# Four-stage transformer kernel on one core: the opening of cross attention moved into the routed network

**Profiler page.** The page is one execution under the profiler, slowest core; times in us unless marked ns, Lnnn a source line. Parts: engine busy times, 40 slices in busy tenths (PEclk is TensorE's granted clock), DMA queues, the critical chain, the costliest instruction groups (busy, mean ns, idle before and its releaser), DMA issues. The chain is left out here.

```text
span 2027.4 us, 25287 instructions
## 1 busy us (share of the span) xinstructions
PE 1866.6 (92%) x8708; PEld 1342.1 (66%) x8708; DVE 1319.0 (65%) x2725; ACT 989.6 (49%) x2084; POOL 854.9 (42%) x577
## 2 busy tenths in 40 slices
PE   5899879995895799999999999999899999999999
PEld 2444434452653577778878887887677777777776
DVE  7988998898413576777877877787543343334433
ACT  5888878895501455556555555555321212112121
POOL 0456666672001344545675576557213232223221
PEclk7999999997996799999999999999999999999999
DMA  5313131314503555565546554555101010000102
GB/s 171 119 53 95 51 85 47 94 55 179 205 0 123 153 161 153 153 172 146 149 133 198 142 152 139 177 166 185 53 16 32 16 32 16 31 16 16 32 0 83
DMA packets 84269, 202.95 MB, mean 100 GB/s; under 512 B 9648, under 2 KB 35504, under 8 KB 77360
## 3 DMA queue, kind: packets, MB, share of 16 engines
q1 hardware_dynamic: 81488, 192.61, 31.5%
q10 hardware_dynamic: 2656, 8.72, 1.2%
HBM read 119.77 MB, written 31.20 MB: 74 GB/s over the span
## 5 line engine op out<-in xcount | busy, mean ns | idle before, releaser
L1375 POOL TENSOR_SCALAR x_expo<-x_expo,x_rsums 128x512 f32<-128x512 f32 x256 | 401.5, 1574 | 340.7 <-DVE x_rsums L1646 339.1
L1539 ACT ACTIVATE x_expo<-x_score_ps,x_neg_max 128x512 f32<-128x512 f32 x256 | 176.5, 690 | 210.4 <-DVE x_neg_max L1641 210.3
L1897 POOL TENSOR_TENSOR f_z_low<-f_z,f_z_high 128x512 fp32r<-128x512 f32 x64 | 83.0, 1297 | 442.7 <-ACT f_z_high L2022 442.7
L2097 DVE SCALAR_TENSOR_TENSOR f_z<-f_up_ps,f_scale_now,f_silu 128x512 f32<-128x512 f32 x64 | 48.1, 751 | 308.1 <-PE f_up_ps L1946 308.0
L378 PEld LDWEIGHTS g_turn_ps<-ident,g_expo 128*128 128x128 f32 x1024 | 116.0, 145 | 161.7 <-DVE g_probs_t L585 124.0
L1720 DVE TENSOR_TENSOR x_probs_low<-x_turn_ps,x_probs_high 128x512 fp32r<-128x512 f32 x256 | 176.3, 689 | 56.5 <-ACT x_probs_high L1574 55.5
L476 ACT ACTIVATE g_expo<-g_expo,g_neg_max 128x512 f32<-128x512 f32 x256 | 182.7, 714 | 50.4 <-DVE g_neg_max L644 50.1
L378 PE MATMUL g_turn_ps<-ident,g_expo 128*128 128x128 f32 x1024 | 165.8, 289 | 35.5 <-DVE g_probs_t L585 31.2
L1476 PE MATMUL x_out_ps<-x_o_now,x_latent_high 128*128 128x512 f32 x512 | 193.1, 418 | 4.2 <-DVE x_res L1734 2.3
L1641 DVE TENSOR_REDUCE x_neg_max<-x_score_ps 128x1 f32<-128x512 f32 x256 | 169.6, 684 | 33.4 <-PE x_score_ps L1392 32.1
L585 DVE COPY g_probs_t<-g_turn_ps 128x512 f32<-128x512 f32 x256 | 174.6, 682 | 25.1 <-PE g_turn_ps L378 23.5
(11 more groups left out here) (246 smaller groups left out, 4118.3 us busy)
## 6 DMA issues: line engine op xcount, KB each, us to landing
x_k_stack<-x_made SPq DMA_DIRECT2D x128, 256.0 KB, 4.7
x_o_now<-o_split SPq DMA_DIRECT2D x24, 1024.0 KB, 4.8
g_neigh<-score_rows SPq DMA_DIRECT2D x64, 256.0 KB, 3.3
x_q_stack<-x_made SPq DMA_DIRECT2D x128, 128.0 KB, 2.4
x_w_now<-w_split SPq DMA_DIRECT2D x24, 640.0 KB, 4.2
o_split<-x_o_now SPq DMA_DIRECT2D x8, 1024.0 KB, 8.2
f_raw<-in_up_gate SPq DMA_DIRECT2D x16, 512.0 KB, 3.7
w_split<-x_w_now SPq DMA_DIRECT2D x8, 640.0 KB, 4.6
```

The lines of the kernel that those rows point to most:

```text
L1375: pool.tensor_scalar(expo[:, n % NE, :], expo[:, n % NE, :], rsums[:, n % 8:n % 8 + 1], None, ALU.mult).then_inc(probs_ready, 1)
L1539: act.activation(expo[:, n % NE, :], score_ps[n % 2][:, :], ACT.Exp, bias=neg_max[:, n % 8:n % 8 + 1], accum_out=sums[:, n % 8:n % 8 + 1]) ...
```

**Old kernel.**

- time, median of 3 runs: 2024.58 us
- the profiled execution, its own time: 2029.19 us
- its span in the profile: 2027.4 us
- TensorE (PE) busy: 1866.6 us, 92%
- VectorE (DVE) busy: 1319.0 us, 65%
- ScalarE (ACT) busy: 989.6 us, 49%
- GpSimd (POOL) busy: 854.9 us, 42%
- granted TensorE clock, mean: 0.968

**Task.**

```python
x = x + graph_attention(ctx_512, layernorm(x), ...)
x = x + routed_ffn(layernorm(x), ...)
x = x + cross_attention(layernorm(x), ctx_512, ...)
x = x + gated_ffn(layernorm(x), ...)

def routed_ffn(x, Wr, br, W1, b1, W2, b2):
    logits = (x @ Wr + br)[..., 0]
    weights, idx = top_k(logits, 64)                  # 64 of 512 rows of each batch
    out_l = gelu(x[idx] @ W1 + b1) @ W2 + b2
    return x.at[idx].add(softmax(weights)[..., None] * out_l)

def cross_attention(hidden_q, kv_c, Wq, w_kc_q, w_kc_kv, W_qr, W_kr, Wo):   # 16 heads
    q_big = einsum('bshk,hkq->bshq', (hidden_q @ Wq.T).reshape(b, s, H, K), w_kc_q)
    kv_rope = kv_c * cos + rotate_half(kv_c) * sin
    scores = einsum('bhsr,bhlr->bhsl', einsum('bshq,hqr->bhsr', q_big, W_qr),
                    einsum('bld,hdr->bhlr', kv_rope, W_kr))
    ctx_c = einsum('bhsl,bld->bhsd', softmax(scores), kv_rope)
    return einsum('bhsd,hkd->bshk', ctx_c, w_kc_kv).reshape(b, s, H * K) @ Wo.T
```

**Modification.** The buffers that cross attention uses first are made before the routed network, at addresses where buffers of the routed network lie whose last use is past by then (its comparison mask, scratch rows, one-hot tiles and the buffers of the down weights). Inside the routed network the queue of SyncE issues cross attention's first loads when the ranks are counted and the one-hot tiles turned; GpSimd rotates the first context; TensorE folds the weights of pairs 0 and 1 between the hidden and the output matmuls, into two banks that the scatter loop uses later; ScalarE and VectorE split them; VectorE takes the statistics of the first four tiles within the scatter loop, and ScalarE their root. Cross attention then starts with the first key product and four rows, each in a row buffer and a bank of its own (the score and turn banks), and its loop starts at step -4 in place of -10. The first keys are copied out ahead of the loop.

```diff
+class SharedRoom:
...
+    def load_first(self, sp, d):
+        sp.dma_start(self.latent_w[:, :, :], d["latent"]).then_inc(self.latent_loaded, 16)
+        for m in range(2):
+            sp.dma_start(self.wq[:, m, :, :], d["wq"][:, 2 * m:2 * m + 2, :]).then_inc(self.wq_loaded[m], 16)
+        sp.dma_start(self.kr_w[:, :, :].rearrange("p m c -> p (m c)").rearrange("p (h r) -> p h r", h=XH), d["wkr"]
+                     ).then_inc(self.table_loaded, 16)
+        for dst, src in ((self.kv_now[:, :], d["ctx_t"][0]), (self.swapped[0:XR, :], d["ctx_t"][0][XR:P]),
+                         (self.swapped[XR:P, :], d["ctx_t"][0][0:XR])):
+            sp.dma_start(dst, src).then_inc(self.context_loaded, 16)
+        for dst, src in ((self.cos_t[:, :], d["cos_t"]), (self.sin_t[:, :], d["sin_t"])):
+            sp.dma_start(dst, src).then_inc(self.table_loaded, 16)
+        for m in range(2):
+            sp.dma_start(self.kckv[:, m, :, :], d["kckv"][:, 2 * m:2 * m + 2, :]).then_inc(self.wo_loaded[m], 16)
+            sp.dma_start(self.wo_t[:, m, :, :], d["wo"][:, 2 * m:2 * m + 2, :]).then_inc(self.wo_loaded[m], 16)
+        for dst, src in ((self.hadamard[:, :], d["hadamard"]), (self.su_up[:, :], d["su_up"])):
+            sp.dma_start(dst, src).then_inc(self.small_loaded, 16)
+
+    def rope(self, pool, b):
+        pool.wait_ge(self.context_loaded, 48 * (b + 1))
+        pool.tensor_tensor(self.kv_now[:, :], self.kv_now[:, :], self.cos_t[:, :], ALU.mult).then_inc(self.rope_step, 1)
+        pool.tensor_tensor(self.swapped[:, :], self.swapped[:, :], self.sin_t[:, :], ALU.mult).then_inc(self.rope_step, 1)
+        pool.wait_ge(self.rope_step, 3 * b + 2)
+        pool.tensor_tensor(self.kv_now[:, :], self.kv_now[:, :], self.swapped[:, :], ALU.add).then_inc(self.rope_step, 1)
+
+    def flat_low(self, pool, b):
+        pool.wait_ge(self.flat_high, b + 1)
+        pool.tensor_tensor(self.kv_flat[1][:, :], self.kv_now[:, :], self.kv_flat[0][:, :].bitcast(F32),
+                           ALU.subtract).then_inc(self.flat_ready, 1)
+
+    def first_weights(self, pe, m, target):
+        pe.wait_ge(self.latent_loaded, 16)
+        pe.wait_ge(self.wq_loaded[m], 16)
+        for c in range(KD):
+            for a in range(2):
+                last = pe.matmul(target[:, c * P + a * XR:c * P + (a + 1) * XR], self.wq[:, m, a, c * P:(c + 1) * P],
+                                 self.latent_w[:, 2 * m + a, :], start=True, stop=True)
+        last.then_inc(self.side_filled, 1)
+
+    def first_highs(self, act, m, source):
+        if m == 0:
+            act.wait_ge(self.table_loaded, 48)
+        act.activation(self.w_now[:, m, 0, KD, :], self.kr_w[:, m, :], ACT.Copy).then_inc(self.kr_high, 1)
+        act.wait_ge(self.side_filled, m + 1)
+        act.activation(self.w_now[:, m, 0, 0:KD, :], source[:, :].rearrange("p (c k) -> p c k", c=KD), ACT.Copy
+                       ).then_inc(self.side_high, 1)
+
+    def first_lows(self, dve, m, source):
+        dve.wait_ge(self.kr_high, m + 1)
+        dve.tensor_tensor(self.w_now[:, m, 1, KD, :], self.kr_w[:, m, :], self.w_now[:, m, 0, KD, :].bitcast(F32),
+                          ALU.subtract).then_inc(self.kr_low, 1)
+        dve.wait_ge(self.side_high, m + 1)
+        dve.tensor_tensor(self.w_now[:, m, 1, 0:KD, :], source[:, :].rearrange("p (c k) -> p c k", c=KD),
+                          self.w_now[:, m, 0, 0:KD, :].bitcast(F32), ALU.subtract).then_inc(self.side_low, 1)
...
+        at = [shared.top - 1184]
+
+        def place(name, shape):
+            where = at[0]
+            at[0] += 4 * math.prod(shape[1:])
+            return nc.alloc_sbuf_tensor_at(name, shape, F32, offset=where)
...
+            sp.wait_ge(count_done, T)
+            sp.wait_ge(turned, 4)
+            shared.load_first(sp, cross)
+
+        @block.gpsimd
+        def _(pool):
+            pool.wait_ge(shared.table_loaded, 48)
+            shared.rope(pool, 0)
+            shared.flat_low(pool, 0)
...
+            pe.wait_ge(turn_copied, 4)
+            for m in range(2):
+                shared.first_weights(pe, m, early_ps[m])
...
-            pe.wait_ge(turn_copied, 4)
+            pe.wait_ge(shared.side_low, 2)
...
+                shared.first_highs(act, m, early_ps[m])
+            act.wait_ge(shared.rope_step, 3)
+            act.activation(shared.kv_flat[0][:, :], shared.kv_now[:, :], ACT.Copy).then_inc(shared.flat_high, 1)
+            act.wait_ge(shared.var_done, 1)
+            act.activation(shared.std[:, 0:NT], shared.std[:, 0:NT], ACT.Sqrt).then_inc(shared.std_done, 1)
...
+                shared.first_lows(dve, m, early_ps[m])
...
+                if 6 <= tile < 6 + 2 * NT and tile % 2 == 0:
+                    dve.wait_ge(x_updated, tile - 5)
+                    ahead = (tile - 6) // 2
+                    dve.bn_stats(next_stats[:, ahead, :], x_res[:, ahead, :]).then_inc(shared.own_stats, 1)
+                if tile == T - 2:
+                    dve.wait_ge(shared.own_stats, NT)
+                    for n in range(NT):
+                        last = dve.bn_aggr(shared.mean_var[:, n, :], next_stats[:, n, :])
+                    last.then_inc(shared.own_stats, 1)
+                    dve.wait_ge(shared.own_stats, NT + 1)
+                    dve.tensor_scalar(shared.std[:, 0:NT], shared.mean_var[:, 0:NT, 1], LN_EPS, None, ALU.add
+                                      ).then_inc(shared.var_done, 1)
...
-            FIRST, END = -10, STEPS + 7
+            FIRST, END = -4, STEPS + 7
+            ROUTED, BEFORE = -100, -50
...
+                if m == 0:
+                    return BEFORE
...
-                return GRAPH * b - 8 + t
+                return GRAPH * b - 8 + t if b else BEFORE + 1 + t
...
-                return 4 * m - 9
+                return 4 * m - 9 if m >= 2 else ROUTED + m
...
-                sp.dma_start(latent_w[:, :, :], d["latent"]).then_inc(latent_loaded, 16)
-                load_wq(0)
-                load_wo(0)
-                load_wq(1)
-                load_wo(1)
-                for dst, src in ((shared.hadamard[:, :], d["hadamard"]), (shared.su_up[:, :], d["su_up"])):
-                    sp.dma_start(dst, src).then_inc(shared.small_loaded, 16)
+                store_weights(0)
+                store_weights(1)
+                load_wq(2)
+                move_keys(0)
...
+                def first_turn(t):
+                    pe.wait_ge(y_ready, t + 1)
+                    for c in range(KD):
+                        last = pe.transpose(first_y_ps[t][:, c * P:(c + 1) * P], expo[:, t, c * P:(c + 1) * P], ident[:, :])
+                    last.then_inc(side_filled, 1)
...
+                side(side_of["keys", 0, 0], "keys", 0, 0)
+                for t in range(NT):
+                    first_turn(t)
...
+                        source = (side_ps if at else first_y_ps[t])[:, :].rearrange("p (c n) -> p c n", c=KD)
...
-                load_context(0)
-                for dst, src in ((cos_t[:, :], d["cos_t"]), (sin_t[:, :], d["sin_t"])):
-                    act.dma_start(dst, src).then_inc(table_loaded, 16)
-                act.dma_start(kr_w[:, :, :].rearrange("p m c -> p (m c)").rearrange("p (h r) -> p h r", h=XH), d["wkr"]
-                              ).then_inc(table_loaded, 16)
-                root(0, slice(0, NT))
+                side(side_of["keys", 0, 0], "keys", 0, 0)
+                for t in range(NT):
...
-                    dve.tensor_scalar(y_row[:, :], x_res[:, tile, :], mean_var[:, tile, 0:1], rstd[:, tile:tile + 1],
+                    dve.tensor_scalar(y_row[:, :] if b else expo[:, t, :], x_res[:, tile, :], mean_var[:, tile, 0:1], rstd[:, tile:tile + 1],
...
-                own_statistics(first)
-                variances(0, first)
                 inverse_roots(0, first)
+                normed(0, 0)
+                normed(0, 1)
+                side(side_of["keys", 0, 0], "keys", 0, 0)
+                normed(0, 2)
+                normed(0, 3)
+                for t in range(NT):
+                    side(side_of["y", 0, t], "y", 0, t)
                 for j in range(FIRST, END):
```

More of the change, by code:

```diff
@@ L715, in step, with __init__, place @@
                                ).then_inc(self.butterfly, 1)
+class SharedRoom:
+    WCOLS = 2 * KD * P + D
+    def __init__(self, nc, sem):
+        F32R = mybir.dt.float32r
+        self.at = 152704
+        end = lambda shape: self.at + 32 * math.ceil(math.prod(shape[1:]) / 8)
+        def place(name, shape, dt=F32, over=None):
+            where = self.at if over is None else over
+            if over is None:
+                self.at = end(shape)
+            return nc.alloc_sbuf_tensor_at(name, shape, dt, offset=where)
+        self.y_split = [place("x_y_high", [P, KD, N], F32R), place("x_y_low", [P, KD, N], F32R)]
+        self.made = place("x_made", [P, 4, N], F32R)
+        self.top = low = self.at
+        self.w_now = place("x_w_now", [P, 2, 2, KD + 1, P], F32R)
```

(92 more changed lines are left out.)

11 lines of the change are left out of this document (2 added, 9 removed).

**Outcome.** The edit saved 1.6% of the run time.

The changed kernel takes 1993.29 us (median of 4 runs, 1991.83 to 1999.18) against 2026.06 us before (4 runs, 2023.24 to 2030.86): a ratio of 0.9841 with a 95% interval from 0.9813 to 0.987, or 32.8 us less. The profiled execution took 1999.18 us, the slowest of the four, and has a span of 1997.3 us; the span of before was 2027.4 us.

What follows compares the result with a forecast made beforehand. The prediction took one long dependency chain, 51.4 us from the seam to the first score matmul with TensorE mostly idle, to set the time. Its terms, 22 + 10 - 8 = 24 us off 2024.6, gave 2001 us, range 1993 to 2010.

Steps and rivals of the forecast that it cites:

- Seam to last row, 29.3 us, shrinks to 7: From 616.5 to 645.8 us, one key product and four overlapping rows remain: an estimated 7 us, 22 less.
- Last row to first score, 22.1 us, shrinks to 12: From the rows to the first score: second fold leaves, first keys move while queries run; 12 us, 10 less.
- the fold that leaves and the earlier copy of the keys: Between rows and first score: second fold (up to 3.67 us) leaves, first keys move during the queries; together 10 us less.
- Folds and statistics bring 8 us back into the routed network: Two folds between hidden and output matmuls cost 4 to 7.3 us, statistics with root in the last loop 2 to 3.
- Everything behind the first score runs as before: From the first score matmul to the end of the kernel, the prediction claimed no change.
- The strongest way to a slower kernel: Narrow folds lower the clock before 28 us of output matmuls, queued weight stores delay first keys; about 2040 us; slower: 0.02.

**Why the prediction was right, and where its sum was off.**

The change saves 32.8 us of 2026.06 us (1.6%); 24 us were forecast, 2001 us with a range of 1993 to 2010, and 1993.3 us lies at its lower edge: the stretches came out as forecast, one cost was put too high, and 4.9 us of the medians lie outside the forecast's terms.

**The main cause is the opening of cross attention, from the seam (the end of the routed network's last update) to the first score matmul: a chain of waits in which no engine is busy for long went from 51.7 to 19.2 us.** In two traces each of both kernels the way from the first hidden matmul to the first score matmul takes 122.0 and 124.0 us before, and 94.2 us after in both: 28 to 30 us of the 32.8.

What made up the chain, by putting one part back at a time:

- Loads, rotation and folds together are the largest part. Put back, they take the opening from 19.2 to 34.2 us, of which the routed network returns 3.6, 11.4 us net, and the kernel took 2009.7 us. Of these the folds alone are worth 1.2 us net (1996.3 us with only them put back); the rest is loads and rotation, which could not begin before the seam.
- One bank for the first four rows costs 6.3 us against four (2004.3 us with the one bank put back).
- Statistics of the first tiles at the head of cross attention cost 1.0 us net in the trace (1997.8 us with them put back), which is less than the 1.4 us by which the routed network differed between two traces of the kernel before.
- The stretch from the last row to the first score fell from 22.1 to 12.5 us. No kernel undid this by itself, but all four with parts put back keep it at 10.0 to 12.5 us, so neither the loads, the folds' place, the bank nor the statistics made it. What is left is the order of work that all of them share, and the traces divide the 9.6 us into three. The queries begin 3.4 us sooner, since the second fold (3.67 us) no longer stands between the rows and them. From there the second keys reach x_made 4.5 us sooner, since the first keys are copied out while the queries run: in the kernel before that step waited 8.06 us, until the DMA of the first keys had landed; now it waits 3.15 us, for its own matmul. And the last 1.6 us are the clock: the third fold, which precedes the first score in both kernels, ran at a granted clock of 0.50 before (664 to 668 us) and of 1.00 after (638 to 642 us). That this is all of it is argued from the traces, not run. The third fold before and after:

```profile
664.42 3.67 PE L1433 MATMUL x_side_ps<-x_latent_w,x_wq 128*128 128x64 f32 x16 [5.50 <-DVE x_made L1680]
```

```profile
640.32 2.00 PE L1527 MATMUL x_side_ps<-x_latent_w,x_wq 128*128 128x64 f32 x16 [0.73 <-DVE x_made L1772]
```

The parts do not add up one by one. On the way to the last row they are 17.4 us (loads, rotation and folds), 6.3 (the bank) and 2.8 (statistics), against 22.9 for all together: in the kernel before the statistics were done while the loads still ran, and GpSimd ended the rotation and the flat split at 636.8 us, under the rows, which went on to 645.8.

The steps of the prediction:

- *Seam to last row, 29.3 us, shrinks to 7.* Measured 29.6 to 6.7. Right.
- *Last row to first score, 22.1 us, shrinks to 12.* Measured 12.5. Right in the size; of its 9.6 us the fold that leaves and the earlier copy of the keys, which the prediction named, hold 7.9, and the clock of the third fold, which it did not name, 1.6.
- *Folds and statistics bring 8 us back into the routed network.* This term was mis-sized: 4.6 us (70.3 to 74.9). The folds took 3.68 us for both, since there TensorE stays at full clock (a granted clock of 1.00 through the hidden and the output matmuls), while the price of up to 3.67 us each was read from a row at half clock:

```profile
623.00:626.70 3.70, 3.67 (x16) 3.48 (x16) 0.00 (x0) 0.00 (x0) 0.00 (x0) 0.50 1.01 367
```

  The statistics lengthened the scatter loop by 1.0 us and not by 2 to 3: with them put back the routed network is 1.0 us shorter. The loop ran at TensorE's pace and left VectorE idle for 1.8 of 14 us, which took part of the work.
- *Everything behind the first score runs as before.* Right within the scatter of the traces as a whole: 1359.5 and 1354.8 us before, 1355.2 and 1355.3 after. But the part behind the last score matmul took 3.3 us less after in both pairs of traces, about half of it (an estimate) because TensorE kept its full clock where the gated network begins, with a granted clock of 1.00 over 20 us against 0.91; that the change caused this is not shown.
- *The strongest way to a slower kernel, a clock that falls during the narrow folds and a queue full of weight stores.* Neither came: the output matmuls behind the folds took 27.69 us against 27.63 before, and the second keys waited for no copy of the first. The price given to it, about 2040 us, does not follow from its terms either: with the saving gone and 28 us on top it would be about 2053 us.

With the measured terms the sum is 22.9 + 9.6 - 4.6 = 27.9 us. In the first pair of traces the account closes: 27.9 us, 4.4 us behind the first score, less 2.1 us by which the stretch ahead of the hidden layer was longer, make 30.2 us, and the two traced executions differ by 30.0 us (2029.19 and 1999.18). The medians are 2.8 us further apart, because the traced execution of the changed kernel was the slowest of its four. Where the three others, at 1991.83 to 1994.32 us, were faster has no trace and stays open. The interval of the ratio runs from 26 to 38 us.

**What to carry to other kernels.**

At a seam between two stages read the chain and not the busy shares: the loads and the row-by-row steps that began at the seam here cost most of their length, and moved under the last dense matmuls of the stage before, with the folds and the statistics, they added 4.6 us to it and took 32.5 us from the opening. Price a piece of TensorE work at the clock of the place that it moves to. And look for a buffer that a copy must leave before its next writer: here that writer waited 8.06 us, and no longer waits for the copy now that it is issued earlier.

**What the runs showed of the hardware.**

TensorE's clock at the seam. In the changed kernel the queries at 630 us ran at a granted clock of 0.50 (1.2 GHz), while with loads, rotation and folds put back the same queries ran at 1.00 (2.4 GHz). The stretches with the queries, changed kernel first, then the kernel with those parts back:

```profile
630.00:635.20 5.20, 5.16 (x12) 3.47 (x11) 0.00 (x0) 0.00 (x1) 0.00 (x0) 0.50 0.68 157
```

```profile
644.70:650.00 5.30, 3.86 (x16) 2.91 (x17) 0.69 (x1) 0.60 (x1) 0.00 (x0) 1.00 0.43 110
```

So the shorter opening gives about 2.5 us back (12.5 against 10.0 us from the last row to the first score). In the changed kernel TensorE idled 2.42 us at the seam and made the first keys and the first row at full clock; the clock fell at about 625 us, in the second row (0.94 from 624.5 to 625.0 us, 0.50 right behind), and stayed at half through the queries. In the other kernel TensorE idled 7.19 us at the seam; the folds, the keys and nearly all of the rows ran at half clock, and it rose at about 643 us, with the last row (0.50 up to 643.0 us, 0.78 from there to 643.5, 1.00 in the queries). The Trainium skill, "TensorE: Matmul & The Clock Gate", Part 1, says that the throttled state is the default and activity releases it, between 1.2 and 2.4 GHz; the traces agree, with granted clocks of 0.50 and 1.00 and nothing between in these two stretches.

VectorE beside GpSimd. With the rotation back at the head of cross attention, the subtraction for the key weights, which reads two operands from SBUF, took 1.11 and 0.75 us while GpSimd rotated; inside the routed network, with GpSimd idle, it took 0.29 and 0.28. The two subtractions that read one operand from PSUM took 0.68 us in the first place and 0.69 in the second. From the kernel with the parts back:

```profile
632.60 1.11 DVE L815 TENSOR_TENSOR x_w_now<-x_kr_w,x_w_now 128x128 fp32r<-128x128 f32 x1 [9.64 <-ACT x_w_now L808]
633.64 0.68 DVE L818 TENSOR_TENSOR x_w_now<-x_side_ps,x_w_now 128x512 fp32r<-128x512 f32 x1
634.24 0.75 DVE L815 TENSOR_TENSOR x_w_now<-x_kr_w,x_w_now 128x128 fp32r<-128x128 f32 x1
```

The Trainium skill, "SBUF — State Buffer", section "Who interferes with whom", says that a VectorE instruction with two SBUF inputs contends with a GpSimd instruction that reads SBUF; these rows agree.
